# Negated score maxima turned into rows by one rounded matmul and a VectorE block mask

## The chip, the cores and the metric

The kernel runs on one core of a Trainium2 chip. The metric is device time in microseconds (us), the median of several runs. Engines in the rows: PE is TensorE's matmuls, PEld its weight loads, DVE is VectorE, ACT is ScalarE, POOL is GpSimd, SP is SyncE. PEq, ACTq and so on are the engines' sequencers.

## The reference, cut to what matters

Two layers of cross attention and feed-forward work on 2048 tokens of 128 features. The change touches the first attention alone: 8 heads, where every query looks at all 2048 context vectors of 96 features.

```python
qh = _split_heads(jnp.einsum('bnq,qi->bni', x, Wq))
kh = _split_heads(jnp.einsum('bmc,ci->bmi', context, Wk))
vh = _split_heads(jnp.einsum('bmc,ci->bmi', context, Wv))
sim = jnp.einsum('hid,hjd->hij', qh, kh) * SCALE
mean = jnp.mean(sim, axis=-1, keepdims=True)
sim = (sim - mean) * ATTN_MATRIX_SCALE + mean
attn = jax.nn.softmax(sim, axis=-1)
out = jnp.einsum('hij,hjd->hid', attn, vh)
```

The mean is the same for all keys of a query, so the softmax is that of 1.5 times the scaled scores. A softmax may have any one number subtracted from all scores of a query; the kernel takes the query's largest score, found by a cheaper matmul.

## The kernel before

The kernel is one program with one instruction stream for each engine, ordered by hand; engines wait for each other by semaphores. Each engine takes its own instructions in order.

**Blocks.** The attention works in 32 blocks, 8 heads by 4 groups of 512 queries. Heads 0 to 6 run in a hardware loop over one head's code (four blocks), head 7 has its own copy of that code. A block has 8 slots (s = 0 to 7); a slot has two tiles of 128 keys. For each tile, TensorE makes the scores (keys by queries) in three matmuls of rounded high and low parts (`mm3`, L1088 to L1092), ScalarE takes the exponential twice, as rounded `p_hi` (L539) and full `p_f` (L545), the difference `p_lo` is taken by GpSimd in slots 0 and 1 (L417) and by VectorE in slots 2 to 7 (L850), and TensorE multiplies by the context in three more matmuls (`values`, L1144). The scores run two slots ahead of the values.

**The maxima.** In slots 0 to 5 of block i, TensorE also makes plain scores of block i + 1 (queries by keys, 16 matmuls at L1123), VectorE takes a maximum of each (L841), and in slot 5 `max_join` (L844) joins them into `neg_max`, 128 queries by 4 tiles of queries, with the sign turned. These are columns, with queries on partitions. The scores need them as a row, with queries along the free axis, since the subtraction is done by the matmul: `ctxT` has a row of ones under its 96 features (row 96), and row 96 of `q_hi` holds the negated maxima. `turn_max` (L1126), at the end of slot 5 on TensorE, makes the row by four transposes of one column each into partition 0 of the bank `Q_BANK`; `max_row` (L528), ahead of the exponentials of the next block on ScalarE, copies it to row 96 of `q_hi`. TensorE waits for that (`mrow_done`, L1228) ahead of the next block's first scores, which come behind slot 6's values. VectorE in slots 5 to 7 has `max_join`, `p_lo` for slot 6, `p_lo` for slot 7 and, behind TensorE's output matmuls (L1245), `add_head` (L853).

**The start.** ScalarE's queue loads x in four chunks. VectorE takes each chunk's row sums, means and centred rows (`ln_centre`, L784 to L786), then the sums of squares (L791), the scale, and normalizes (L800). GpSimd meanwhile writes constants (L347 to L377): the ones of `ctxT`, zeros under `q_lo`, the identity (L354, L355), `B_h`, masks, and last the selector `sel` as a sum of two tiles built by memset and affine select (L373 to L377). Then it waits for VectorE's `A_lo`, copies the first head's projection, and makes `ctxT_lo` (L390), for which it needs ScalarE's `ctxT_hi`. Block 0's maxima are made before the loop by 16 matmuls, `max_join`, `q_low` (L834), `turn_max(0)`, `max_row(0, 0)`; TensorE waits for the row before it projects block 1's queries.

Of the kernel before, what the change touches and what calls it, by code (L numbers as in the profile page):

```python
# [5 lines left out]
P = 128  # L6
# [7 lines left out]
def two_layer_xattn_ffn(nc: bass.Bass, t, out):  # L14
# [39 lines left out]
    with stack:  # L54
# [22 lines left out]
        xT_lo = sb("xT_lo", [P, N], F32R)  # L77
        eps_ln = sb("eps_ln", [P, 1])
        scratch = sb("scratch", [P, 1])
        ctxT = sb("ctxT", [C + 1, N])  # L80
        ident = sb("ident", [P, P])
        ones_col = sb("ones_col", [P, 1])

# [32 lines left out]

        att = ExitStack()
        sba = sb_in(att)
        ctxT_hi = sba("ctxT_hi", [C + 1, N], F32R)
        ctxT_lo = sba("ctxT_lo", [C + 1, N], F32R)  # L120
        ctx_k = sba("ctx_k", [P, TT, C + 1])
        ctx_hi = sba("ctx_hi", [P, TT, C + 1], F32R)
        ctx_lo = sba("ctx_lo", [P, TT, C + 1], F32R)
# [1 line left out]
        A_lo = sba("A_lo", [P, H0, C], F32R)  # L125
        Bh = sba("B_h", [C + 1, H0, D + 1])
        Acur = sba("A_current", [P, 2, C], F32R)
        q_hi = sba("q_hi", [C + 1, 2, W], F32R)
        q_lo = sba("q_lo", [C + 1, 2, W], F32R)
        mx_part = sba("max_part", [P, TC, TC])  # L130
        neg_max = sba("neg_max", [P, TC])
        o_sb = sba("o_sb", [C + 1, W])
        rden = sba("recip_den", [P, TC])
        pro = ExitStack()
# [142 lines left out]
        def chunk(ap, n):  # L277
            return ap[:, n * W:(n + 1) * W]

        def f32(ap):  # L280
            return ap.bitcast(F32)
# [9 lines left out]
        def values_bank(r):  # L291

            return 4 + r if r < 4 else 5 + (r - 4) % 3
# [44 lines left out]
        def _(pool):  # L338
            links = [0]

            def link(ins):

                links[0] += 1
                ins.then_inc(pool_chain, 1)
                pool.wait_ge(pool_chain, links[0])

            pool.memset(ctx_k[:, :, C:C + 1], 1.0).then_inc(c_ones, 1)  # L347
            pool.wait_ge(c_ones, 1)
            pool.memset(ctxT[C:C + 1, :], 1.0).then_inc(c_ones, 1)
            pool.wait_ge(c_ones, 2)  # L350
            pool.memset(f32(q_lo[C:C + 1, :, :]), 0.0).then_inc(c_rest, 1)
            pool.wait_ge(c_rest, 1)
            pool.memset(eps_ln[:], LN_EPS).then_inc(c_ones, 1)
            link(pool.memset(ident[:], 0.0))  # L354
            pool.affine_select(out=ident[:], in_=ident[:], compare_op=ALU.not_equal, fill=1.0, base=0,  # L355
                               pattern=[[-1, P]], channel_multiplier=1).then_inc(c_ident, 1)
            link(pool.memset(Bh[:], 0.0))
            pool.memset(Bh[C:C + 1, :, D:D + 1], 1.0).then_inc(B_zero, 1)
            pool.wait_ge(B_zero, 1)
# [126 lines left out]
        def _(act):  # L486
            def copy(o, i):
                return nc.scalar.activation(o, i, ACT.Copy)  # L488
# [36 lines left out]
                act.wait_ge(proj_done, n + 1)  # L525
                copy(q_hi[0:C, i % 2, :], ps[0:C, Q_BANK, :]).then_inc(qh_done, 1)

            def max_row(i, n):  # L528
                act.wait_ge(negT_done, n + 1)
                copy(q_hi[C:C + 1, i % 2, :], ps[0:1, Q_BANK, :]).then_inc(mrow_done, 1)  # L530

            def exps(i, j, first=False):

                g = i * PAIRS + j
# [16 lines left out]
            q_high(0, 0)  # L551
            copy(ctx_hi[:], ctx_k[:]).then_inc(ctx_hi_done, 1)
            load_function(ACT.Exp)
            max_row(0, 0)
            q_high(1, 1)
            act.wait_ge(B_done, 1)
            act.wait_ge(B_zero, 1)
# [4 lines left out]
            def act_body(h, last):  # L562
                for qb in range(NC):
                    i = h * NC + qb
                    more = not (last and qb == NC - 1)
                    for s in range(PAIRS):
                        if s == 6 and more:
                            max_row(qb + 1, i + 1)
                        if s == 7 and not more:
                            o_copy(i)  # L570
                        if s < 6 or more:
                            exps(*((i, s + 2) if s < 6 else (i + 1, s - 6)))
                        if last and qb and s == 3:
                            ln_square(2, qb - 1)
                        if s == 7 and not (last and qb >= NC - 2):
                            q_high(qb, i + 2)
# [195 lines left out]
        def _(dve):  # L772
# [71 lines left out]
            def max_join(read):  # L844
                dve.wait_ge(mx_read, read)
                nc.vector.tensor_reduce(neg_max[:], mx_part[:], AX, ALU.max, negate=True).then_inc(negm_done, 1)

            def p_low(i, j):
                dve.wait_ge(pf_done, i * PAIRS + j + 1)
                nc.vector.tensor_tensor(p_lo[:, j % 4, :], p_f[:, j % 2, :], f32(p_hi[:, j % 4, :]),  # L850
                                        ALU.subtract).then_inc(pl_done, 1)
# [13 lines left out]
                max_block(0, k, first=True)  # L865
            max_join(NMX)
            q_low(0, 0)

            dve.wait_ge(ld_l1, LD_L1)
            nc.vector.tensor_reduce(abs_sum[:], wt_raw[:], AX, ALU.add, apply_absolute_value=True).then_inc(abs_done, 1)  # L870
# [10 lines left out]
            def dve_body(h, last):  # L881
                for qb in range(NC):
                    i = h * NC + qb
                    more = not (last and qb == NC - 1)
                    for s in range(PAIRS):
                        for k in range(MX_FROM[s], MX_FROM[s + 1]):
                            if more:
                                max_block(i + 1, k)
                            if k == MX_FROM[s] and 0 < s < len(MX_SLOTS) - 1:
                                p_low(i, s + 1)  # L890
                        if more:
                            if s == 2:
                                q_low(qb + 1, i + 1)
                            if s == len(MX_SLOTS) - 1:
                                max_join(i * MXI + 2 * NMX)
                        if last and qb and s == 2:
                            dve.wait_ge(mx_read, NMX + i * MXI + (MX_FROM[3] if more else 0))
                            ln_centre(2, qb - 1)
                        if last and qb and s == 4:
                            ln_sums(2, qb - 1)  # L900
                        if len(MX_SLOTS) - 1 <= s < PAIRS - 1:
                            p_low(i, s + 1)
                        if s == PAIRS - 1:
                            add_head(qb, i)
# [180 lines left out]
        def _(pe):  # L1085
# [40 lines left out]
            def turn_max(n):  # L1126
                pe.wait_ge(negm_done, n + 1)
                pe.wait_ge(ql_done, n + 1)
                for k in range(TC):
                    last = nc.tensor.transpose(ps[0:1, Q_BANK, k * P:(k + 1) * P], neg_max[:, k:k + 1], ident[:])  # L1130
                last.then_inc(negT_done, 1)

            def scores(i, j):

# [27 lines left out]
            for k in range(NMX):  # L1162
# [3 lines left out]
                if k % 2:  # L1166
                    h = k // 2
                    last = mm(ps[0:C, 2 + h // 4, (h % 4) * D:(h % 4 + 1) * D], wv0[:, h, :], wo0[:, h, :], start=True, stop=True)
            last.then_inc(B_done, 1)
            turn_max(0)  # L1170
            pe.wait_ge(mrow_done, 1)
            project(1, 1)
# [80 lines left out]
            def values_rows(r):  # L1253
                if r == 7:
                    pe.wait_ge(v_copied, 5)
                for b in range(4):
                    keys = slice((4 * r + b) * M, (4 * r + b + 1) * M)
                    for half in range(2):
                        last = mm(ps[half * M:(half + 1) * M, values_bank(r), b * D:(b + 1) * D], ctxT[:, keys], wv1[:],
                                  start=True, stop=True)  # L1260
                last.then_inc(v_done, 1)

# [73 lines left out]


            for n in range(NC):
                mm(ps[:, n, :], wk1[:], chunk(ctxT, n), start=True, stop=True).then_inc(kT_done, 1)

            ln_turn(3)

# [192 lines left out]
```

## Time and profile before

| What | us |
|---|---|
| median of 3 runs | 1269.48 (1269.29 to 1274.58) |
| span of the profiled execution, first to last instruction | 1268.2 |
| TensorE busy with matmuls | 1182.9 |
| VectorE busy | 872.7 |
| ScalarE busy | 717.4 |
| GpSimd busy | 285.9 |

The profiled execution has its span alone as its own time; what lies around it is taken as the difference to the median, 1.3 us. Busy times overlap, and a busy time is no path: a matmul is shown for 0.40 us while the next one starts 0.23 us behind it.

### The profile page before, as it was taken

To read this page: it belongs to the slowest core of one execution; us is meant where nothing else is said; L and a number is where in the kernel's file an instruction comes from. 1 tells how busy PE (TensorE), PEld (TensorE's weight loads), DVE (VectorE), ACT (ScalarE), POOL (GpSimd) and SP (SyncE) were. 2 spreads that over 40 slices of the span, in tenths; PEclk is the share of its full clock that TensorE was granted. 3 is DMA by queue.
4 is the path that set the end of the run, shared out by engine and by line. 5 is a ranking of instruction groups with operands and counts; after the bars stand their busy time and mean duration, and the time that the engine had idled before them with its cause. 6 is when DMAs were issued, how large, how long until landed. Compare 5 with 4: busy or idle time off the path is not lost.

```text
span 1268.2 us, 16191 instructions
## 1 busy us (share of the span) xinstructions
PE 1182.9 (93%) x5418; PEld 886.1 (70%) x5418; DVE 872.7 (69%) x1352; ACT 717.4 (57%) x892; POOL 285.9 (23%) x181
## 2 busy tenths in 40 slices
PE   2899999999999999999999999999997899789857
PEld 2677777777777777777777777777776566567635
DVE  6676766666777666667676666676766677757588
ACT  3455556566555565665555656655565444444664
POOL 5422221332111111221111112211111000355324
PEclk9899999999999999999999999999998999879976
DMA  5000000000000000000000000000000000000001
GB/s 163 19 19 19 3 9 0 0 0 0 0 0 0 0 0 0 0 0 0 0 0 0 0 0 0 0 0 1 1 1 1 1 1 1 1 1 1 1 0 34
DMA packets 9109, 8.73 MB, mean 7 GB/s; under 512 B 3026, under 2 KB 7828, under 8 KB 8980
## 3 DMA queue, kind: packets, MB, share of 16 engines
q1 hardware_dynamic: 4756, 6.40, 1.6%
q10 hardware_dynamic: 4320, 1.90, 0.6%
q8 instruction: 19, 0.31, 0.1%
q14 instruction: 14, 0.11, 0.0%
HBM read 7.25 MB, written 1.05 MB: 7 GB/s over the span
## 4 chain that ended last, share of the span: by engine, by line
PE 82%; DVE 10%; ACT 3%; issue 3%; DMA 1%; POOL 1%; ACTq 0%; DVEq 0%; POOLq 0%
PE ps L1090 21%; PE ps L1092 20%; PE ps L1091 20%; PE ps L1123 9%; PE ps L1361 3%; PE ps L1245 2%; PE ps L1376 2%; PE ps L1097 2%; DVE max_part L841 2%; PE ps L1130 1%; DMA x_tok<-in_x_dram 1%; DVE act_lo L973 1%; DVE hidden_sq_sum L1059 1%; PE ps L1299 1%; DVE x_centred L800 1%
## 5 line engine op out<-in xcount | busy, mean ns | idle before, releaser
L539 ACT ACTIVATE p_hi<-ps 128x1024 fp32r<-128x1024 f32 x256 | 263.1, 1028 | 348.7 <-PE ps L1092 348.7
L841 DVE TENSOR_REDUCE max_part<-ps 128x1 f32<-128x512 f32 x512 | 336.7, 684 | 82.0 <-PE ps L1123 81.6
L417 POOL TENSOR_TENSOR p_lo<-p_full,p_hi 128x1024 fp32r<-128x1024 f32 x64 | 152.1, 2400 | 715.5 <-ACT p_full L545 715.5
L545 ACT ACTIVATE p_full<-ps 128x1024 f32<-128x1024 f32 x256 | 260.9, 1019 | 0.0
L850 DVE TENSOR_TENSOR p_lo<-p_full,p_hi 128x1024 fp32r<-128x1024 f32 x192 | 241.4, 1257 | 27.3 <-ACT p_full L545 27.2
L1123 PE MATMUL ps<-ctxT_hi,q_hi 96*128 96x512 f32 x512 | 204.7, 410 | 6.5 <-DVE max_part L841 5.4
L1090 PE MATMUL ps<-p_hi,ctx_hi 128*97 128x512 f32 x512 | 205.4, 401 | 1.7 <-POOL p_lo L417 1.1
L1090 PE MATMUL ps<-q_hi,ctxT_hi 97*128 97x512 f32 x512 | 206.1, 403 | 0.5 <-ACT p_full L545 0.5
L1092 PE MATMUL ps<-q_hi,ctxT_lo 97*128 97x512 f32 x512 | 202.6, 396 | 0.0
L1092 PE MATMUL ps<-p_hi,ctx_lo 128*97 128x512 f32 x512 | 202.4, 395 | 0.0
L1091 PE MATMUL ps<-q_lo,ctxT_hi 97*128 97x512 f32 x512 | 202.0, 395 | 0.0
L1091 PE MATMUL ps<-p_lo,ctx_hi 128*97 128x512 f32 x512 | 201.7, 394 | 0.0
L856 DVE RECIPROCAL recip_den<-ps 128x4 f32<-128x4 f32 x32 | 5.8, 183 | 182.9 <-PE ps L1245 182.9
L1123 PEld LDWEIGHTS ps<-ctxT_hi,q_hi 96*128 96x128 f32 x512 | 97.2, 190 | 49.0 <-DVE max_part L841 23.4
L1090 PEld LDWEIGHTS ps<-q_hi,ctxT_hi 97*128 97x128 f32 x512 | 97.4, 190 | 23.6 <-ACT p_full L545 0.6
L1091 PEld LDWEIGHTS ps<-q_lo,ctxT_hi 97*128 97x128 f32 x512 | 97.8, 191 | 22.0
L1092 PEld LDWEIGHTS ps<-q_hi,ctxT_lo 97*128 97x128 f32 x512 | 96.6, 189 | 22.7
L1092 PEld LDWEIGHTS ps<-p_hi,ctx_lo 128*97 128x97 f32 x512 | 83.0, 162 | 35.9 <-issue 0.2
L1091 PEld LDWEIGHTS ps<-p_lo,ctx_hi 128*97 128x97 f32 x512 | 84.0, 164 | 31.1
L1090 PEld LDWEIGHTS ps<-p_hi,ctx_hi 128*97 128x97 f32 x512 | 83.8, 164 | 30.2 <-issue 2.5
L973 DVE TENSOR_TENSOR act_lo<-act_full,act_hi 128x512 fp32r<-128x512 f32 x60 | 47.5, 797 | 12.6 <-ACT act_hi L488 12.4
L449 POOL TENSOR_SCALAR kT<-act_full,mask_pair 128x512 f32<-128x512 f32 x12 | 20.0, 1671 | 129.2 <-ACT act_full L488 129.2
(239 smaller groups left out, 1345.4 us busy)
## 6 DMA issues: line engine op xcount, KB each, us to landing
weight_stage<-in_w_dram SPq DMA_DIRECT2D x3, 576.0 KB, 3.7
x_tok<-in_x_dram ACTq DMA_DIRECT2D x4, 256.0 KB, 12.1
out_dram<-x_tok SPq DMA_DIRECT2D x4, 256.0 KB, 2.3
ctxT<-in_ctxT_dram SPq DMA_DIRECT2D x1, 768.0 KB, 8.7
ctx_k<-in_ctx_dram ACTq DMA_DIRECT2D x1, 768.0 KB, 11.3
wq0T<-in_wq_dram SPq DMA_DIRECT2D x1, 512.0 KB, 3.6
wo<-in_wo_dram SPq DMA_DIRECT2D x1, 512.0 KB, 10.1
wk0T<-in_wk_dram SPq DMA_DIRECT2D x1, 384.0 KB, 4.9
```

The source lines that it names most:

```text
L417: pool.tensor_tensor(p_lo[:, j % 4, :], p_f[:, j % 2, :], f32(p_hi[:, j % 4, :]), ALU.subtract).then_inc(pl_pool_done, 1)
L539: nc.scalar.activation(p_hi[:, j % 4, :], src, ACT.Exp, scale=SCORE0).then_inc(ph_done, 1)
L545: nc.scalar.activation(p_f[:, j % 2, :], src, ACT.Exp, scale=SCORE0).then_inc(pf_done, 1)
L841: nc.vector.reduce_max(mx_part[:, k // NC, k % NC:k % NC + 1], ps[:, max_bank(k, first), :], axis=AX).then_inc(mx_read, 1)
L850: nc.vector.tensor_tensor(p_lo[:, j % 4, :], p_f[:, j % 2, :], f32(p_hi[:, j % 4, :]), ALU.subtract).then_inc(pl_done, 1)
L973: nc.vector.tensor_tensor(act_lo[:, u % 4, :], act_f[:, u % 4, :], f32(act_hi[:, u % 4, :]), ALU.subtract).then_inc(lo_done, 1)
L1090: mm(o, l_hi, r_hi, start=start, stop=False)
L1091: mm(o, l_hi, r_lo, start=False, stop=False)
L1092: return mm(o, l_lo, r_hi, start=False, stop=stop)
L1097: last = nc.tensor.transpose(bank4(b)[:, k, :], src(k), ident[:])
L1123: mm(ps[:, max_bank(k, first), :], q_hi[0:C, i % 2, qt * P:(qt + 1) * P], ctxT_hi[0:C, kc * W:(kc + 1) * W], start=True, stop=True).then_i ...
L1361: last = mm(ps[:, u % 2 * 2 + b // 2, b % 2 * HP * M:(b % 2 + 1) * HP * M], qT1[rows, batch].rearrange("p r q -> p (r q)"), kT1[rows, batc ...
```

## The change

The four transposes become one matmul: `neg_max` (now of the rounded type, 128x4) is the stationary operand, and the moving operand is a rounded identity, read four times side by side, 512 columns. Each of the four output partitions then holds the maxima of one tile of queries, four times over. VectorE multiplies this by a mask of 4x512, one where the column belongs to the partition's own tile, and writes the product to rows 96 to 99 of `q_hi`; with ones in rows 96 to 99 of `ctxT`, the contraction adds them up. The contraction has 100 rows where it had 97. GpSimd makes the rounded identity and the mask, right behind the identity. On VectorE the multiply stands in slot 6, ahead of `p_lo` for slot 7; in the start it stands behind `q_low(0, 0)`, ahead of the sums of the ternary weights. Rounding the maxima changes no result beyond rounding, since the same number is subtracted above and below the fraction line.

```diff
-        ctxT = sb("ctxT", [C + 1, N])
+        ctxT = sb("ctxT", [C + TC, N])
...
-        ctxT_hi = sba("ctxT_hi", [C + 1, N], F32R)
-        ctxT_lo = sba("ctxT_lo", [C + 1, N], F32R)
+        ctxT_hi = sba("ctxT_hi", [C + TC, N], F32R)
+        ctxT_lo = sba("ctxT_lo", [C + TC, N], F32R)
...
-        q_hi = sba("q_hi", [C + 1, 2, W], F32R)
-        q_lo = sba("q_lo", [C + 1, 2, W], F32R)
+        q_hi = sba("q_hi", [C + TC, 2, W], F32R)
+        q_lo = sba("q_lo", [C + TC, 2, W], F32R)
...
-        neg_max = sba("neg_max", [P, TC])
+        neg_max = sba("neg_max", [P, TC], F32R)
+        ident_r = sba("ident_rounded", [P, P], F32R)
+        tile_mask = sba("own_query_tile", [TC, W])
...
-            pool.memset(ctxT[C:C + 1, :], 1.0).then_inc(c_ones, 1)
+            pool.memset(ctxT[C:C + TC, :], 1.0).then_inc(c_ones, 1)
...
-            pool.memset(f32(q_lo[C:C + 1, :, :]), 0.0).then_inc(c_rest, 1)
+            pool.memset(f32(q_lo[C:C + TC, :, :]), 0.0).then_inc(c_rest, 1)
...
             pool.affine_select(out=ident[:], in_=ident[:], compare_op=ALU.not_equal, fill=1.0, base=0,
                                pattern=[[-1, P]], channel_multiplier=1).then_inc(c_ident, 1)
+            pool.wait_ge(c_ident, 1)
+            pool.tensor_copy(ident_r[:], ident[:]).then_inc(c_ident, 1)
+            link(pool.memset(tile_mask[:], 1.0))
+            link(pool.affine_select(out=tile_mask[:], in_=tile_mask[:], compare_op=ALU.is_ge, fill=0.0, base=0,
+                                    pattern=[[1, W]], channel_multiplier=-P))
+            pool.affine_select(out=tile_mask[:], in_=tile_mask[:], compare_op=ALU.is_ge, fill=0.0, base=P - 1,
+                               pattern=[[-1, W]], channel_multiplier=P).then_inc(c_ident, 1)
...
-            def max_row(i, n):
-                act.wait_ge(negT_done, n + 1)
-                copy(q_hi[C:C + 1, i % 2, :], ps[0:1, Q_BANK, :]).then_inc(mrow_done, 1)
...
-            max_row(0, 0)
...
-                        if s == 6 and more:
-                            max_row(qb + 1, i + 1)
...
+            def max_rows(i, n):
+
+                dve.wait_ge(negT_done, n + 1)
+                nc.vector.tensor_tensor(q_hi[C:C + TC, i % 2, :], ps[0:TC, Q_BANK, :], tile_mask[:],
+                                        ALU.mult).then_inc(mrow_done, 1)
...
             q_low(0, 0)
+            dve.wait_ge(c_ident, 3)
+            max_rows(0, 0)
...
+                            if s == len(MX_SLOTS):
+                                max_rows(qb + 1, i + 1)
...
-                for k in range(TC):
-                    last = nc.tensor.transpose(ps[0:1, Q_BANK, k * P:(k + 1) * P], neg_max[:, k:k + 1], ident[:])
-                last.then_inc(negT_done, 1)
+                mm(ps[0:TC, Q_BANK, :].rearrange("t (a q) -> t a q", a=TC), neg_max[:],
+                   ident_r[:].unsqueeze(1).broadcast_to([P, TC, P]), start=True, stop=True).then_inc(negT_done, 1)
...
+            pe.wait_ge(c_ident, 2)
             turn_max(0)
```

Two matmuls of the second layer read `ctxT[0:C + 1]` where they read all of `ctxT`.

## Rows read from the trace of the kernel before

**Rows 1.** The page's first part: busy us, share of the span, instructions.

```profile
PE 1182.9 (93%) x5418; PEld 886.1 (70%) x5418; DVE 872.7 (69%) x1352; ACT 717.4 (57%) x892; POOL 285.9 (23%) x181
```

**Rows 2.** Busy time in stretches: start:end, length, engines, granted clock, DMA share, GB/s.

```profile
600.00:700.00 100.00, 100.00 (x449) 75.84 (x448) 71.35 (x107) 60.23 (x67) 14.69 (x8) 1.00 0.00 0
121.00:125.00 4.00, 4.00 (x13) 2.82 (x12) 3.08 (x5) 1.94 (x2) 0.00 (x0) 0.57 0.01 5
```

**Rows 3.** Groups by line and form: busy us, mean ns | idle us before.

```profile
L1130 PE MATMUL ps<-ident,neg_max 128*1 128x128 f32 x128 | 19.6, 277 | 2.0 <-DVE q_lo L834 2.0
...
L1339 PE MATMUL ps<-ctxT,wk 97*128 97x512 f32 x8 | 3.6, 592 | 0.0
...
L834 DVE TENSOR_TENSOR q_lo<-ps,q_hi 96x512 fp32r<-96x512 f32 x32 | 21.6, 677 | 0.0
```

**Rows 4.** Timeline, TensorE around one turn: start us, duration us, engine, line.

```profile
615.35 0.60 PE L1130 MATMUL ps<-ident,neg_max 128*1 128x128 f32 x4
...
615.68 0.16 PEld L1090 LDWEIGHTS ps<-p_hi,ctx_hi 128*97 128x97 f32 x1
615.71 0.48 PE L1090 MATMUL ps<-p_hi,ctx_hi 128*97 128x512 f32 x1
...
616.03 0.40 PE L1091 MATMUL ps<-p_lo,ctx_hi 128*97 128x512 f32 x1
...
616.26 0.39 PE L1092 MATMUL ps<-p_hi,ctx_lo 128*97 128x512 f32 x1
...
616.96 0.19 PEld L1090 LDWEIGHTS ps<-q_hi,ctxT_hi 97*128 97x128 f32 x1
...
618.36 0.16 PEld L1090 LDWEIGHTS ps<-p_hi,ctx_hi 128*97 128x97 f32 x1
```

**Rows 5.** Timeline, VectorE and ScalarE around the same turn.

```profile
614.29 1.23 DVE L850 TENSOR_TENSOR p_lo<-p_full,p_hi 128x1024 fp32r<-128x1024 f32 x1
...
616.13 0.59 ACT L488 ACTIVATE q_hi<-ps 1x512 fp32r<-1x512 f32 x1
616.14 1.23 DVE L850 TENSOR_TENSOR p_lo<-p_full,p_hi 128x1024 fp32r<-128x1024 f32 x1 [0.62 <-ACT p_full L545]
```

**Rows 6.** The chain of waits, first 45 us: start us, us, what.

```profile
2.40 14.06 DMA x_tok<-in_x_dram
...
18.10 2.37 DVE row_var L791 x4
```

**Rows 7.** Timeline, GpSimd and VectorE in the start.

```profile
10.44 1.16 POOL L375 TENSOR_SCALAR_AFFINE_SELECT sel_lo_rows<-sel_lo_rows 48x1024 f32<-48x1024 f32 x1
11.68 2.33 POOL L377 TENSOR_TENSOR sel<-sel_hi_rows,sel_lo_rows 48x1024 fp32r<-48x1024 f32 x1
...
13.77 0.28 DVE L785 TENSOR_SCALAR row_mean<-row_sum 128x4 f32<-128x4 f32 x1
...
15.40 0.17 DVE L785 TENSOR_SCALAR row_mean<-row_sum 128x4 f32<-128x4 f32 x1
...
16.48 0.69 DVE L784 TENSOR_REDUCE row_sum<-x_tok 128x4 f32<-128x512 f32 x1 [0.19 <-DMA x_tok<-in_x_dram]
```

**Rows 8.** Groups by line and form, GpSimd.

```profile
L373 POOL MEMSET sel_hi_rows<- 48x1024 f32 x1 | 0.9, 945 | 0.0
...
L401 POOL CAST wq_hi<-weight_stage 128x128 fp32r<-128x128 f32 x1 | 0.3, 306 | 0.0
```

**Rows 9.** Timeline, the first turn, ahead of the loop.

```profile
43.39 1.01 PE L1130 MATMUL ps<-ident,neg_max 128*1 128x128 f32 x4 [1.96 <-DVE q_lo L834]
...
44.44 0.58 ACT L488 ACTIVATE q_hi<-ps 1x512 fp32r<-1x512 f32 x1 [9.80 <-PE ps L1130]
...
46.05 0.63 PE L1092 MATMUL ps<-xT_hi,A_current 128*96 128x512 f32 x1
```

**Rows 10.** Timeline, VectorE and GpSimd while the chunks are normalized.

```profile
22.70 4.56 POOL L390 TENSOR_TENSOR ctxT_lo<-ctxT,ctxT_hi 97x2048 fp32r<-97x2048 f32 x1 [0.34 <-ACT ctxT_hi L488]
...
22.82 4.99 DVE L800 TENSOR_TENSOR x_centred<-x_centred,row_scale 128x512 f32<-128x512 f32 x1
```

More of the change, by code:

```diff
@@ L1258, in values_rows @@
                     for half in range(2):
-                        last = mm(ps[half * M:(half + 1) * M, values_bank(r), b * D:(b + 1) * D], ctxT[:, keys], wv1[:],
+                        last = mm(ps[half * M:(half + 1) * M, values_bank(r), b * D:(b + 1) * D], ctxT[0:C + 1, keys], wv1[:],
                                   start=True, stop=True)
@@ L1338, in _ @@
             for n in range(NC):
-                mm(ps[:, n, :], wk1[:], chunk(ctxT, n), start=True, stop=True).then_inc(kT_done, 1)
+                mm(ps[:, n, :], wk1[:], chunk(ctxT[0:C + 1, :], n), start=True, stop=True).then_inc(kT_done, 1)
             ln_turn(3)
```

## The prediction

> **What bounds the kernel now.** I read the page first: TensorE is busy for 93% of the span [rows 1]. A busy share is an average over stages, so the next view is the busy time in stretches. In 100 us out of the middle of the attention loop TensorE has no idle time at all, at a granted clock of 1.00 (the 2.4 GHz level), while VectorE is busy for 71 us and ScalarE for 60 us [rows 2]. There the price of an edit is the TensorE time that it adds or takes away; work on the other two engines costs nothing as long as it ends before TensorE asks for it. Then I followed the chain of waits over the first 45 us, where TensorE mostly waits. It runs through the arrival of the last chunk of x at 16.46 and then straight through VectorE's layer-norm steps up to the row variances [rows 6]. There a delay of VectorE is a delay of everything.
>
> **The four transposes become one matmul.** The by-form list has 128 transposes, 4 for each of 32 blocks, of 277 ns each [rows 3]. That duration is no price, since matmuls overlap; the price is the distance between starts. The four start at 615.35, the next matmul at 615.71, the one behind it at 616.03 [rows 4]. So turn and follower hold TensorE for 0.68 us. Part of that is the follower's weight load, which starts only at 615.68: four short transposes can't cover it. Every other 512-column matmul of the loop starts 0.23 after the one before (616.03 to 616.26). The new matmul has 512 columns of a rounded type, like these, so turn and follower should take 2 x 0.233 = 0.465 us, and the weight load goes under it. Saved: 0.21 us per block. All 31 blocks with a turn in the loop look alike in the timeline: 31 x 0.21 = **6.5 us**. Bounds for the new matmul: no 512-column row is under 0.23. The dearest is the unrounded one at L1339: 592 ns for each of 8 records, two for each matmul [rows 3], so 1.2 us at most. Its operands are plain fp32, the new ones are rounded, so I take 0.233.
>
> The Trainium skill, "TensorE: Matmul & The Clock Gate", section "Back-to-back issue gap", puts the isolated gap at N/2.4 + 2.5 ns, 216 ns for 512 columns. By that the saving would be 0.68 - 0.43 = 0.25 us per block and the total 1.2 us better than mine; the traced distance is 0.23, and I keep it.
>
> **The copy leaves ScalarE, a multiply comes to VectorE.** ScalarE loses 0.59 us per block (616.13) [rows 5]. It gains nothing by it: its next work is the exponentials of the next block's first scores, which TensorE has yet to compute. VectorE gains one operation of 4x512 from PSUM. No such row exists; the nearest is q_lo (L834), PSUM and SBUF in, rounded type out, 512 elements, 677 ns [rows 3]. A floor is the 0.17 of VectorE's small operations [rows 7], a ceiling the 1.23 of a 1024-element p_lo [rows 5]. I take 0.68. When does it run? The new matmul starts at the turn and ends some 0.40 later; VectorE has finished p_lo for slot 6 at 614.29 + 1.23 = 615.52 [rows 5], so it is waiting. The rows are then there at 0.40 + 0.05 + 0.68 + 0.05 = 1.18 us after the turn's start. Who waits: TensorE, ahead of the next block's first scores. Their weight load starts 1.61 after the turn now (616.96 - 615.35), and 1.40 when the turn is 0.21 shorter [rows 4]. Slack 0.22. Now the copy ends at 616.72 and the load starts at 616.96 [rows 4, 5], so a like margin of 0.24 holds already. Queued behind the multiply on VectorE is p_lo for slot 7. It would run from 1.13 to 2.36 after the turn; TensorE's values matmul of slot 7 loads weights at 3.01 now (618.36), at 2.80 then. Slack 0.4. What covers both is the six values matmuls of slot 6; without that cover each microsecond would be paid 31 times. Cost: 0.
>
> **Three more rows in the tiles.** Partitions run in parallel: no cost in the copies, memsets and contractions. The code of the later stages is only sliced back to the old shape.
>
> **The first turn.** It stands on the chain, at the lower clock level: 4 transposes 1.01 us, copy 0.58 us [rows 9]. A 512-column matmul there takes 0.63 [rows 9] and the multiply 0.68: **-0.3 us**. The sums of the ternary weights move behind the multiply, 1.5 us later; their matmul stands behind the first two pairs of scores, twelve matmuls of 0.4 us at that clock, which cover it.
>
> **GpSimd's new constants.** This is the term that is easy to cost at nothing. Between the identity and its later constants GpSimd gets a cast of 128x128 (0.31 [rows 8]), a memset of 4x512 (half of 0.94 [rows 8]) and two affine selects of 4x512 (half of 1.16 each [rows 7]), with three hand-overs of 0.08: together 2.2 us. GpSimd is idle from 14.0 until A_lo, so its own later work isn't late. But what now ends at 14.01, the sum that makes sel (11.68 + 2.33) [rows 7], moves to about 13.9 to 16.2, and that is where VectorE centres the chunks of x. The trace shows what then happens: the small row_mean operation at 13.77 took 0.28 in place of 0.17 and ended just after GpSimd's sum did [rows 7]; and the layer norm's multiply L800 took 4.99 us, where q_lo of the same 512 elements takes 0.68 [rows 3], from just after GpSimd's ctxT_lo began to just after it ended [rows 10]. A VectorE operation with SBUF operands stands still while GpSimd's two-input sum runs. If the sum gets in first, chunk 1 is centred some 2.1 us later than now; if VectorE gets in once before it, chunk 2's row_mean waits instead, 1.5 us. VectorE had only 0.19 to spare before the last chunk (16.48) [rows 7], and behind it the chain is unbroken [rows 6]. So the start gets **1.8 us** longer; bounds 0 (the two miss each other) and 2.6 (all of GpSimd's new work, a little dearer than halves).
>
> The Trainium skill, "SBUF — State Buffer", section "Who interferes with whom", says that the pair of ports shared by the two engines goes to whichever instruction starts first, for its whole length, and counts any GpSimd instruction that reads SBUF. By it the affine select before the sum would hold VectorE too, and the loss lies nearer 2.3 us; no row here shows VectorE waiting for an affine select.
>
> **Sum:** -6.5 - 0.3 + 1.8 = -5.0 us. The profiled execution has a span of 1268.2, 1.3 us under the median of the runs, 1269.48; I keep that difference. 1269.48 - 5.0 = **1264.5 us**, -0.4%. About 0.5%, 6.3 us, is what a measurement of this kernel can tell from no change, so this counts as no change, if just.
>
> **The rivals.**
> - *The start costs nothing.* For it: GpSimd idles long after its constants, and DMA arrival moves from run to run. Against it: 0.19 of slack. Time 1269.5 - 6.8 = 1262.7, faster by a hair over 0.5%. A little clock luck leads here too: a stretch such as 121 to 125, at a mean clock of 0.57 [rows 2], costs 4 x 0.43 = 1.7 us and may come or go when things shift. Chance 0.33.
> - *The max rows come late.* Place: TensorE's wait ahead of the next block's first scores. Slack 0.22, so a stall begins when the multiply takes over 0.90 us; at 1.06 it eats the whole gain (0.16 x 31 = 5 us); at its ceiling of 1.23 the stall is 0.33, 31 times = 10 us, and the time 1274.7; a late start of VectorE of another 0.05 leads to 1276.3, slower by over 0.5%. (The new matmul at L1339's price would end there too.) Against it: L834 has the same form and takes 0.68 at each of its 32 uses. Chance 0.08.
> - *The change doesn't shorten the turn:* the matmul with a repeated operand reads slower, about 0.45 us. Then 0.45 + 0.23 is what the turn takes now, and the time is 1269.5 - 0.3 + 1.8 = 1271. No row has such an operand. Chance 0.05.
>
> **How the numbers follow.** Forecast 0.54, first rival 0.33, second 0.08, third 0.05. Faster 0.33; within 0.5% 0.54 + 0.05 = 0.59; slower 0.08. The range runs from 1260.8 (first rival with the clock stretch gone) to 1268.5 (start 2.6, a new clock stretch of 1.7, and 0.05 of stall per block); it leaves out the second and third rivals, and some of the tails.
>
> **What would show it.** Right: one matmul per turn, the follower's weight load under it, and each loop block 0.21 shorter; the multiply near 0.68 with no wait of TensorE for it; GpSimd's sum for sel ending near 16 and a VectorE operation at 13.8 to 17 stretched to about 2 us; the row variances ending near 22. Wrong: turns 0.45 us long, TensorE idle behind the multiply in each block, or row variances that still end at 20.48 [rows 6].

## The result and the profile after

The changed kernel takes 1268.59 us (median of 20 runs, 1264.72 to 1271.88), the kernel before 1271.95 in the same comparison (20 runs, 1268.92 to 1274.58): ratio 0.9978, interval 0.9969 to 0.9987. That is a gain of 0.2%, 2.8 us (1.7 to 3.9) by the ratio, 3.4 by the two medians, inside the 0.5% that the prediction counts as no change. The forecast was a gain of 5.0. The median of the kernel before was also 2.5 us higher than that of the three runs the prediction started from.

The page's first part, answering to [rows 1]:

```profile
PE 1180.4 (93%) x5322; PEld 880.3 (69%) x5322; DVE 896.7 (71%) x1384; ACT 698.9 (55%) x860; POOL 287.5 (23%) x185
```

96 matmuls are gone, three for each of 32 turns, and 32 operations moved from ScalarE to VectorE. The span is 1267.8 against 1268.2, which looks like nothing at all. I therefore cut both spans at the first and at the last turn of the timeline (b1 is an experiment below: the code of before, plus constants that nothing reads):

| us | before | after | b1 |
|---|---|---|---|
| start to first turn | 43.39 | 45.03 | 44.96 |
| first to last turn, 31 blocks | 884.46 | 878.10 | 884.84 |
| last turn to the end | 340.35 | 344.67 | 343.30 |

The last part is 3 us longer in b1 than in before although its code is the same, so one profile can't tell a few us there. What the change does must be read from the other two parts; of the 6.4 us by which the middle part is shorter, 1.7 belong to one block in which the clock was low in the trace of before and not in this one (the last section). So I read the rest from block to block. From the timeline of before, one turn and the next:

```profile
587.14 0.60 PE L1130 MATMUL ps<-ident,neg_max 128*1 128x128 f32 x4
615.35 0.60 PE L1130 MATMUL ps<-ident,neg_max 128*1 128x128 f32 x4
```

The same in the timeline of after, with what surrounds the second turn, answering to [rows 4, 5] (start us, duration us, engine, line; in brackets the idle time ahead and what ended it):

```profile
584.18 0.39 PE L1141 MATMUL ps<-ident_rounded,neg_max 128*4 128x512 f32 x1
...
611.17 1.22 DVE L858 TENSOR_TENSOR p_lo<-p_full,p_hi 128x1024 fp32r<-128x1024 f32 x1
...
612.24 0.39 PE L1141 MATMUL ps<-ident_rounded,neg_max 128*4 128x512 f32 x1
...
612.45 0.16 PEld L1102 LDWEIGHTS ps<-p_hi,ctx_hi 128*97 128x97 f32 x1 [0.36 <-DVE p_lo L858]
612.47 0.45 PE L1102 MATMUL ps<-p_hi,ctx_hi 128*97 128x512 f32 x1
...
612.67 0.68 DVE L853 TENSOR_TENSOR q_hi<-ps,own_query_tile 4x512 fp32r<-4x512 f32 x1 [0.27 <-PE ps L1141]
612.76 0.40 PE L1103 MATMUL ps<-p_lo,ctx_hi 128*97 128x512 f32 x1
...
613.70 0.19 PEld L1102 LDWEIGHTS ps<-q_hi,ctxT_hi 100*128 100x128 f32 x1
```

A block takes 28.06 us (612.24 - 584.18) where it took 28.21; the medians of the 31 blocks differ by 0.145. The turn itself lasts 0.23 (612.24 to 612.47), as forecast. The follower takes 0.29 (to 612.76), not 0.23: its weight load does not go under the turn, as each other load of this stretch goes under the matmul ahead of it, but starts at 612.45, 0.06 after VectorE's p_lo of slot 6 has ended (611.17 + 1.22 = 612.39). In the loop TensorE never waits for the masked rows: they are written at 613.35, and the load that needs them comes at 613.70.

The list of waits, weight loads (what waited, for what; us in total, times, longest):

```profile
PEld ps L1102 <- DVE p_lo L858: 10.1, 28, 0.4
```

28 times 0.36: the 28 blocks of the hardware loop. Most of the 0.36 lies under the turn itself; what TensorE loses is the 0.06 to 0.07 by which the follower is longer than 0.23. (In the three turns of head 7, turn and follower take 0.57 to 0.59.) The follower reads `p_hi`, not `p_lo`: in the program the wait for `p_lo` (`pe.wait_ge(*low_count(i, s))`) stands ahead of all six values matmuls of the slot. Whether a wait placed behind the follower would do as well as an earlier `p_lo`, no run here shows.

The start, answering to [rows 7]:

```profile
13.52 2.33 POOL L386 TENSOR_TENSOR sel<-sel_hi_rows,sel_lo_rows 48x1024 fp32r<-48x1024 f32 x1
13.74 2.14 DVE L787 TENSOR_SCALAR row_mean<-row_sum 128x4 f32<-128x4 f32 x1
...
19.57 2.46 DVE L793 TENSOR_REDUCE row_var<-squares 128x4 f32<-128x512 f32 x4
```

GpSimd's sum for sel runs 13.52 to 15.85, 1.84 later than it did, and the small row_mean, 0.17 us by itself, stands from 13.74 to 15.88. The row variances end at 22.03 in place of 20.48 [rows 6]: 1.55 us later in this pair of profiles. In the profiles of the experiments below they end at 20.71 to 20.91 where the constants aren't there or stand late (b2, c1, c3, c7), and at 21.02 to 22.04 where they stand early (b1, c2, c4, c5, c6). By the medians of all eleven that is 1.2, not 1.55; the trace of before was the earliest of its kind. The first turn, answering to [rows 9]:

```profile
45.03 0.40 PE L1141 MATMUL ps<-ident_rounded,neg_max 128*4 128x512 f32 x1 [1.97 <-DVE q_lo L836]
45.54 0.68 DVE L853 TENSOR_TENSOR q_hi<-ps,own_query_tile 4x512 fp32r<-4x512 f32 x1 [0.66 <-PE ps L1141]
...
46.28 0.74 PE L1102 MATMUL ps<-xT_hi,A_current 128*96 128x512 f32 x1 [0.85 <-DVE q_hi L853]
```

From turn to projection 1.25 us; before, 1.69 (43.39 to 45.08): -0.44. But the two turns ran at different clocks. In the trace of before the granted clock had fallen to 0.50 (the 1.2 GHz level) at 43.00 to 44.50; in that of after it was still 1.00 (2.4 GHz) from 44.50 to 45.50. The code of before at a clock of 1.00 from 42.50 to 44.50 is in the trace of b2, an experiment below; here the projection of before, and then b2's turn and projection:

```profile
45.08 0.74 PE L1090 MATMUL ps<-xT_hi,A_current 128*96 128x512 f32 x1 [0.67 <-ACT q_hi L488]
```

```profile
43.06 0.60 PE L1132 MATMUL ps<-ident,neg_max 128*1 128x128 f32 x4 [1.96 <-DVE q_lo L834]
...
44.33 0.54 PE L1092 MATMUL ps<-xT_hi,A_current 128*96 128x512 f32 x1 [0.68 <-ACT q_hi L488]
```

That is 1.27 against 1.25: at equal clock the change wins 0.02 here, and the rest of the 0.44 is the clock. The sum of the three for this pair of profiles is -0.145 x 31 - 0.44 + 1.55 = -3.4 us; with 0.02 and 1.2 for the last two it is -3.3. Both lie inside the interval of the ratio.

### The profile page after: what moved, and what is told of

Its sections match the earlier page's. It is cut to its first block, busy times and chain, and to the rows that moved or that the text cites. A ratio compares the mean times of both kernels' runs of the same rounds, so it can differ in the third digit from the quotient of the medians.

```text
span 1267.8 us, 15997 instructions
## 1 busy us (share of the span) xinstructions
PE 1180.4 (93%) x5322; PEld 880.3 (69%) x5322; DVE 896.7 (71%) x1384; ACT 698.9 (55%) x860; POOL 287.5 (23%) x185
## 4 chain that ended last, share of the span: by engine, by line
PE 83%; DVE 10%; ACT 3%; issue 2%; DMA 1%; POOL 1%; DVEq 0%; ACTq 0%
PE ps L1102 21%; PE ps L1104 20%; PE ps L1103 20%; PE ps L1135 9%; PE ps L1373 3%; PE ps L1257 2%; PE ps L1388 2%; DVE max_part L843 2%; PE ps L1109 1%; DMA x_tok<-in_x_dram 1%; DVE act_lo L985 1%; PE ps L1311 1%; DVE x_centred L802 1%; DVE hidden_sq_sum L1071 1%; ACT x_centred L497 1%
## 5 line engine op out<-in xcount | busy, mean ns | idle before, releaser
L1102 PE MATMUL ps<-q_hi,ctxT_hi 100*128 100x512 f32 x512 | 206.0, 402 | 0.5 <-DVE threshold L888 0.5
L1104 PE MATMUL ps<-q_hi,ctxT_lo 100*128 100x512 f32 x512 | 203.1, 397 | 0.0
L1103 PE MATMUL ps<-q_lo,ctxT_hi 100*128 100x512 f32 x512 | 202.5, 395 | 0.0
L1102 PEld LDWEIGHTS ps<-q_hi,ctxT_hi 100*128 100x128 f32 x512 | 97.4, 190 | 23.4 <-issue 0.6
L1103 PEld LDWEIGHTS ps<-q_lo,ctxT_hi 100*128 100x128 f32 x512 | 97.7, 191 | 22.2
L1104 PEld LDWEIGHTS ps<-q_hi,ctxT_lo 100*128 100x128 f32 x512 | 96.7, 189 | 22.6
```

Of the source, the lines that this page charges most:

```text
L1102: mm(o, l_hi, r_hi, start=start, stop=False)
L1103: mm(o, l_hi, r_lo, start=False, stop=False)
L1104: return mm(o, l_lo, r_hi, start=False, stop=stop)
```

## The experiments

Ratios are to the kernel before, timed on the same chip. Experiments marked "single run" have one time beside their profile; what is said of them rests on the trace. In the expectations "the kernel after" is the changed kernel.

**c2: p_lo of slot 6 ahead of the last maximum and the join.** If that p_lo holds the follower, it has only to end earlier.

```diff
                             if k == MX_FROM[s] and 0 < s < len(MX_SLOTS) - 1:
                                 p_low(i, s + 1)
+                        if s == len(MX_SLOTS) - 1:
+                            p_low(i, s + 1)
...
-                        if len(MX_SLOTS) - 1 <= s < PAIRS - 1:
+                        if len(MX_SLOTS) <= s < PAIRS - 1:
                             p_low(i, s + 1)
```

> VectorE takes p_lo of slot 6 ahead of the last maximum and the join. Theory 'p_lo 6': behind the new turn, the next matmul's weight load waits for that p_lo and starts 0.21 us after the turn, so turn and follower take 0.53 us and not 0.465. Then here the load starts with the turn, turn and follower take 0.46 to 0.48, a block 28.00 us and not 28.07, the kernel 2 us less than the changed one: ratio 0.9962. The join is late by up to 1.2 us then and has some 0.05 us left before the turn; if that is not enough, the turn itself waits and up to all of it is lost again. Rival 'narrow weights or repeated operand': the follower is late whatever p_lo does, a block stays at 28.07, ratio 0.9978.

1264.75 us (6 runs, 1262.31 to 1266.54), ratio 0.9937 [0.9920, 0.9955]. Its timeline around one turn:

```profile
583.37 0.40 PE L1143 MATMUL ps<-ident_rounded,neg_max 128*4 128x512 f32 x1
...
608.90 1.22 DVE L858 TENSOR_TENSOR p_lo<-p_full,p_hi 128x1024 fp32r<-128x1024 f32 x1
...
611.35 0.40 PE L1143 MATMUL ps<-ident_rounded,neg_max 128*4 128x512 f32 x1
611.35 0.16 PEld L1104 LDWEIGHTS ps<-p_hi,ctx_hi 128*97 128x97 f32 x1
611.58 0.40 PE L1104 MATMUL ps<-p_hi,ctx_hi 128*97 128x512 f32 x1
```

Now the load goes under the turn (both at 611.35), the follower comes 0.23 behind and is followed 0.23 later (611.81), and the block takes 27.98, others in the middle of the loop 27.97 to 28.01. Against before that is 0.22 a block, what the prediction had expected (0.21). The wait for VectorE's p_lo is gone from the list of waits. The expectation feared a late join, and in two blocks of head 7 the turn does wait for it: they take 29.27 and 29.32 in place of 29.16 and 29.20. The time fell by more than expected: the ratio is below the 0.9962 that was on record, and the medians differ by 3.8 us, of which the blocks explain 2.2 (the third, which differs by its clock, left out). The first turn came 0.66 earlier than in the profile of after (44.37), though the row variances end at 22.03 in both; why stays open.

**c4: 128 columns of maxima in place of 4** (single run), the added ones set to zero by one more GpSimd operation. The rival was that a load behind a stationary operand of four columns is slow.

```diff
-        neg_max = sba("neg_max", [P, TC], F32R)
+        neg_max = sba("neg_max", [P, P], F32R)
...
-                mm(ps[0:TC, Q_BANK, :].rearrange("t (a q) -> t a q", a=TC), neg_max[:],
+                mm(ps[:, Q_BANK, :].rearrange("t (a q) -> t a q", a=TC), neg_max[:],
```

> The stationary operand of the turn is padded from 4 to 128 columns with zeros. Theory 'p_lo 6': nothing changes in the loop, the follower's weight load still starts 0.21 us after the turn and a block takes 28.07 us. Rival 'narrow weights': the switch between 4 and 97 columns costs the 0.06 us, the follower starts 0.235 after the turn and a block takes 28.00.

```profile
613.19 0.39 PE L1142 MATMUL ps<-ident_rounded,neg_max 128*128 128x512 f32 x1
613.42 0.16 PEld L1103 LDWEIGHTS ps<-p_hi,ctx_hi 128*97 128x97 f32 x1 [0.27 <-DVE p_lo L859]
```

1266.49 us. The load waits for p_lo as in after, and blocks in the middle of the loop take 28.06 to 28.11, none the 28.00 of the rival. The number of columns is not the cause.

**c6: the identity written out four times** (single run), 512 columns, in place of 128 read four times.

```diff
-        ident_r = sba("ident_rounded", [P, P], F32R)
+        ident_r = sba("ident_rounded", [P, TC, P], F32R)
...
-                   ident_r[:].unsqueeze(1).broadcast_to([P, TC, P]), start=True, stop=True).then_inc(negT_done, 1)
+                   ident_r[:], start=True, stop=True).then_inc(negT_done, 1)
```

> The moving operand of the turn is a written-out identity of 512 columns, not one of 128 read four times. Theory 'p_lo 6': nothing changes in the loop, follower 0.295 us after the turn, a block 28.07 us; the start is later still, since GpSimd's cast has 512 columns and not 128 (some 0.4 us more ahead of its sum). Rival 'repeated operand': follower 0.235 after the turn, a block 28.00.

```profile
611.41 0.39 PE L1141 MATMUL ps<-ident_rounded,neg_max 128*4 128x512 f32 x1
611.63 0.16 PEld L1102 LDWEIGHTS ps<-p_hi,ctx_hi 128*97 128x97 f32 x1 [0.36 <-DVE p_lo L858]
```

1267.33 us, blocks of 28.07. The repeated operand costs nothing. The other half of the expectation misses: the start does not come later, its row variances end at 21.92 (the last section shows why).

**b2: the kernel before with the early p_lo** (single run; the edit of c2).

> The kernel before, with its four transposes, and p_lo of slot 6 ahead of the last maximum and the join on VectorE. Theory (in the kernel before the follower is held by the four transposes' own weight loads and the follower's, and p_lo of slot 6, which ends 0.17 us into the turn, is hidden behind them): turn and follower stay at 0.67 to 0.68 us and the blocks within 0.02 us of 28.21; the early p_lo is worth something only with the one matmul. Rival (p_lo of slot 6 holds the follower there too): turn and follower fall to 0.60 or less and the blocks to 28.14 or less.

```profile
612.15 1.22 DVE L850 TENSOR_TENSOR p_lo<-p_full,p_hi 128x1024 fp32r<-128x1024 f32 x1
...
614.60 0.60 PE L1132 MATMUL ps<-ident,neg_max 128*1 128x128 f32 x4
...
614.93 0.16 PEld L1092 LDWEIGHTS ps<-p_hi,ctx_hi 128*97 128x97 f32 x1
614.95 0.48 PE L1092 MATMUL ps<-p_hi,ctx_hi 128*97 128x512 f32 x1
```

1272.12 us beside 1273.61 for one run of before. p_lo ends at 613.37, 1.2 us ahead of the turn, and yet the load starts 0.33 into the turn, as it did [rows 4]; blocks take 28.23. So in the kernel before it was the four transposes that held the follower, and p_lo was hidden behind them. The change uncovered it.

**c5: the multiply done twice** (single run), the first time into a spare tile that nothing reads, to find the slack of the max rows.

```diff
                 dve.wait_ge(negT_done, n + 1)
+                nc.vector.tensor_tensor(spare[C:C + TC, :], ps[0:TC, Q_BANK, :], tile_mask[:], ALU.mult)
                 nc.vector.tensor_tensor(q_hi[C:C + TC, i % 2, :], ps[0:TC, Q_BANK, :], tile_mask[:],
```

> The kernel after, with the masking multiply done a second time into a spare tile that nothing reads, behind the first: VectorE gets 0.68 us more in each block ahead of p_lo of slot 7. Theory (p_lo of slot 7 had a slack of about 0.4 us ahead of slot 7's values matmul): TensorE idles ahead of that matmul for 0.2 to 0.4 us in each block, blocks of 28.3 to 28.4, 7 to 11 us more in all. Rival (VectorE's margin behind the multiply is larger than 0.7 us): blocks stay at 28.07 and the time within 2 us of the kernel after.

```profile
614.47 0.39 PE L1143 MATMUL ps<-ident_rounded,neg_max 128*4 128x512 f32 x1
...
615.51 0.67 DVE L855 TENSOR_TENSOR q_hi<-ps,own_query_tile 4x512 fp32r<-4x512 f32 x1
...
616.21 1.23 DVE L860 TENSOR_TENSOR p_lo<-p_full,p_hi 128x1024 fp32r<-128x1024 f32 x1
616.23 0.19 PEld L1104 LDWEIGHTS ps<-q_hi,ctxT_hi 100*128 100x128 f32 x1 [0.36 <-DVE q_hi L855]
```

1272.40 us; blocks of 28.20, 0.13 more than after. Both expectations miss. The place is another than I expected: TensorE waits for the rows (13.0 us of its weight loads' time in 32 waits, the first turn's 1.8 among them), not for p_lo of slot 7. And the multiply that counts starts 1.04 after the turn in place of 0.43, 0.61 later, which costs 0.13: the rows had a slack of about 0.48, where the prediction gave them 0.22. In after they are there at 613.35, 0.35 ahead of their weight load: 0.07 earlier after the turn than forecast, and the load is 0.06 later. The rest, some 0.13, is that the prediction measured to the start of the weight load, and the load runs 0.23 ahead of its matmul (613.70, and the matmul at 613.93), so that a part of its delay costs nothing. The start of c5, too, has the code of after, and its row variances end at 21.02 instead of 22.03: x came 0.5 us earlier (row sum at 12.52, not 13.02), VectorE centred chunk 1 ahead of the sum for sel, and chunk 2's row_mean took 1.28. So what the early constants cost depends on when x arrives.

**b1: the constants alone** (single run): the rounded identity and the mask are added to the kernel before at the place where the changed kernel builds them, and nothing reads them.

> The kernel before, with the rounded identity and the block mask built by GpSimd at the place where the kernel after builds them, and used by nothing. Theory (the constants alone lengthen the start): sel's sum starts near 13.5 in place of 11.68, the row_mean at 13.8 takes about 2.1 us in place of 0.28, row variances end near 22.0 in place of 20.48, the first turn comes 1.5 us later (44.9 in place of 43.39), blocks stay 28.21. Rival (the late start of the kernel after comes from its other edits, such as the larger memsets or tiles, or from a later arrival of x): row variances end within 0.4 of 20.48.

```profile
13.52 2.33 POOL L386 TENSOR_TENSOR sel<-sel_hi_rows,sel_lo_rows 48x1024 fp32r<-48x1024 f32 x1
13.71 2.17 DVE L794 TENSOR_SCALAR row_mean<-row_sum 128x4 f32<-128x4 f32 x1
...
19.58 2.46 DVE L800 TENSOR_REDUCE row_var<-squares 128x4 f32<-128x512 f32 x4
```

1274.81 us. The same rows as in after, to 0.03 us; variances end at 22.04, the first turn stands at 44.96 (before 43.39), and blocks take 28.23. Nothing else of the change is needed to lengthen the start.

**c1: the constants late.** In the changed kernel the same lines stand behind `ctx_lo` at the end of GpSimd's constants.

```diff
-            pool.wait_ge(c_ident, 1)
-            pool.tensor_copy(ident_r[:], ident[:]).then_inc(c_ident, 1)
-            link(pool.memset(tile_mask[:], 1.0))
...
             pool.tensor_tensor(ctx_lo[:], ctx_k[:], f32(ctx_hi[:]), ALU.subtract).then_inc(ctx_lo_done, 1)
+            pool.wait_ge(c_ident, 1)
+            pool.tensor_copy(ident_r[:], ident[:]).then_inc(c_ident, 1)
+            link(pool.memset(tile_mask[:], 1.0))
...
```

> GpSimd's three new constants stand behind ctx_lo instead of behind the identity. Theory 'shared port': VectorE's row_mean of chunk 1 waits for GpSimd's two-input sum only because the constants move that sum; then the sum for sel ends at 14.0 again, the small row_mean takes 0.28 us and not 2.14, the row variances end at 20.5 and not 22.0, and the kernel is 1.5 us faster than the changed one: ratio to the kernel before 0.9966 where the changed one has 0.9978. Rival 'the start is later for another reason' (code size, arrival of x): the row variances still end near 22.0 and the ratio stays 0.9978. Loop blocks stay at 28.07 us by both.

```profile
11.62 2.33 POOL L379 TENSOR_TENSOR sel<-sel_hi_rows,sel_lo_rows 48x1024 fp32r<-48x1024 f32 x1
13.75 0.23 DVE L787 TENSOR_SCALAR row_mean<-row_sum 128x4 f32<-128x4 f32 x1
...
18.38 2.46 DVE L793 TENSOR_REDUCE row_var<-squares 128x4 f32<-128x512 f32 x4
```

1267.33 us (7 runs, 1264.30 to 1267.97), ratio 0.9958 [0.9942, 0.9974]. The sum ends at 13.95, 0.20 after row_mean has begun, row_mean takes 0.23, and the first turn stands at 43.84, 1.19 earlier than in after. The last chunk of x came 0.36 later here than in the trace of before (its row sum starts at 16.84, there at 16.48 [rows 7]), which is why it isn't 1.55. Blocks stay at 28.07.

**c3: both repairs**, the edits of c1 and c2 together.

> The kernel after with both repairs: the new constants behind ctxT_lo on GpSimd, and p_lo of slot 6 ahead of the last maximum on VectorE. Theory (two separate losses, a start of 1.2 to 1.6 us and 0.08 us in each of 31 blocks): the two add up. Blocks of 27.98 us, turn and follower 0.465, sel's sum starting near 11.6, row_mean near 13.8 under 0.3 us, row variances ending at 20.5 to 20.9; 1.2 us under the kernel with p_lo first alone and 2.6 under the one with late constants alone, ratio to before 0.992 to 0.993. Rival (what is won in the start is lost again further on, as TensorE then waits for something else ahead of the loop): time equal to that with p_lo first alone, ratio 0.994, with the first turn less than 0.8 us earlier.

1264.18 us (5 runs, 1263.81 to 1266.13), ratio 0.9942 [0.9928, 0.9955]. In the trace both gains are there and add up: first turn at 43.27, 1.10 ahead of c2's 44.37; blocks of 27.98. From the first turn to the last it takes 877.22, c2 877.40, so the loop gives nothing back. In the times c3 is 3.2 us under c1 (2.6 expected) but only 0.6 under c2 (1.2 expected), the ratio is the 0.994 of the rival, and the intervals of c2 and c3 cover each other. That the gains add up is therefore shown by the traces alone; by them the rival's condition (a first turn less than 0.8 earlier) is not met.

**c7: both repairs, and ctxT_lo held back** on GpSimd until VectorE has normalized the chunks of x. This has nothing to do with the change. It tests the reading of [rows 10] on which the prediction rested its view of the start.

```diff
             pool.wait_ge(ctx_hi_done, 1)
+            pool.wait_ge(ln_n, NC)
             pool.tensor_tensor(ctxT_lo[:], ctxT[:], f32(ctxT_hi[:]), ALU.subtract).then_inc(ctx_lo_done, 1)
```

> As the kernel with both repairs, and GpSimd begins ctxT_lo only when VectorE has normalized all chunks of x. Theory (VectorE's multiplies with operands in SBUF stand still while GpSimd's two-input operation runs): the four normalizing multiplies take 0.7 us each, 2.8 in all in place of about 6.9, the transposes behind them and the first turn come about 4 us earlier, and the time is 4 us less than that of the kernel with both repairs, ratio to before about 0.989. Rival 1 (the 4.99 us of that multiply were not GpSimd's doing): it keeps its 4.99 and the time doesn't move. Rival 2 (ctxT_lo, now ending near 29, or the constants behind it are late for the first scores): the multiplies shrink, but the loop starts less than 1 us earlier, and the time gains less than 1 us.

The four normalizing multiplies in the timeline of c3, and then of c7:

```profile
21.97 6.87 DVE L802 TENSOR_TENSOR x_centred<-x_centred,row_scale 128x512 f32<-128x512 f32 x4
```

```profile
21.85 2.56 DVE L803 TENSOR_TENSOR x_centred<-x_centred,row_scale 128x512 f32<-128x512 f32 x4
...
24.57 4.56 POOL L393 TENSOR_TENSOR ctxT_lo<-ctxT,ctxT_hi 100x2048 fp32r<-100x2048 f32 x1 [1.90 <-DVE x_centred L803]
...
38.88 0.39 PE L1144 MATMUL ps<-ident_rounded,neg_max 128*4 128x512 f32 x1 [1.97 <-DVE q_lo L837]
```

1259.69 us (5 runs, 1256.83 to 1262.72), ratio 0.9904 [0.9885, 0.9922]: the fastest version here, 1.0% under before. 6.87 us become 2.56, the first turn comes at 38.88 in place of 43.27, 4.39 us earlier, and the median falls by 4.5 against c3. What is won in the start arrives at the end.

## Why the prediction was wrong, point by point

**Four transposes become one matmul: the step that failed**, and in it the words "the weight load goes under it". The turn cost 0.23 as priced, but the follower's load waits for p_lo of slot 6, turn and follower take 0.52 to 0.53, not 0.465, and 31 blocks at 0.145 give 4.5 us, not 6.5. The prediction had the number in hand: it worked out that p_lo of slot 6 ends at 615.52, and the turn started at 615.35 [rows 4, 5]. It used this only to say that VectorE would be waiting. Its question "Who waits" was put for the masked rows and for p_lo of slot 7, not for this one: slot 6's values wait for it right behind the turn. Behind four transposes the load starts 0.33 into the turn in any case, later than p_lo's end at 0.17; behind one matmul it could have started with the turn. c2 gives the missing part back, and b2 shows that it was covered before.

**The multiply.** 0.68, measured 0.682 at each of 32; TensorE never waits for its rows in the loop. Cost 0, as said. The slack was sized too small, 0.22 against about 0.48 (c5), half of the difference because it was taken to the start of the load.

**Three more rows.** The weight loads of `q_hi` take 0.19 with 100 rows as with 97 [rows 4]: no cost, as said.

**The first turn.** -0.44 for -0.3 looks right, but by luck. The term rested on a low clock on both sides (1.01 for the transposes, 0.63 for the new matmul). In after the turn ran at the higher level, and its matmul takes 0.40; at that level the old code takes 1.27 (b2) and the new one 1.25. The change itself is worth 0.02 there.

**GpSimd's constants.** In the profile of after the mechanism came as told: sum for sel at 13.5 to 15.9 (forecast 13.9 to 16.2), a VectorE operation stretched to 2.14, variances at 22.03 (forecast "near 22"). Price 1.55 for 1.8. b1 and c1 pin it to the constants' place. Its size is less sure: over all profiles it is 1.2, and with an early x (c5) the variances end only 0.54 later than in before. The first rival, a start that costs nothing, is part of the truth in such a run.

The Trainium skill, "SBUF — State Buffer", section "Who interferes with whom", says that a VectorE tensor_scalar, row_mean's kind, can use the pair of ports shared with GpSimd, and is then locked out for the length of a GpSimd instruction that took it first; the trace agrees with 13.74 + 2.14 = 15.88 against 13.52 + 2.33 = 15.85. The 2.3 us of loss that the prediction drew from it were not reached; that an affine select holds VectorE as well, c6 shows below, with 0.44 in place of 0.17.

**The base.** The prediction started from 1269.48, the median of three runs, which are among the 20 timed with the result (median 1271.95): two of them are the second and third lowest, the other is the highest. The gain of 3.4 us from the trace on that base would have been 1266.1, inside the range. So the measured 1268.59, 0.1 above the range, is made of a gain 1.6 us smaller and a base 2.5 us higher. (The low end of that range, 1260.8, is 1261.0 by its own terms, 1269.5 - 6.8 - 1.7.) That the base would move by half the size of the forecast gain, the prediction did not count in.

**The rivals.** The start cost something; the max rows weren't late; the repeated operand is read at full pace (c6). What was true was not on the list: a wait behind the turn that takes the place of part of the one removed.

## What to carry to other kernels

When a stretch of the bounding engine is made shorter, list everything that the next instruction waits for, with the time at which each ends, and not only the thing that was removed: the second-latest becomes the price. A slack that is measured to the start of a weight load is a little small: a load that came 0.21 late cost 0.06 (after), and one that came 0.29 late lengthened the block by 0.13 (c5). Compare stretches of two traces only at the same granted clock. Constants have a place in time: built where the engine idles anyway, the same constants let the loop begin 1.1 to 1.2 us earlier (c3 against c2, c1 against after).

## What the runs showed of the hardware

GpSimd and VectorE hold each other up in both directions. In c6 the constants run a little later, and VectorE gets in ahead of the sum for sel (timeline):

```profile
13.14 1.16 POOL L384 TENSOR_SCALAR_AFFINE_SELECT sel_lo_rows<-sel_lo_rows 48x1024 f32<-48x1024 f32 x1
...
13.89 0.44 DVE L787 TENSOR_SCALAR row_mean<-row_sum 128x4 f32<-128x4 f32 x1
14.37 0.69 DVE L788 TENSOR_TENSOR x_centred<-x_tok,row_mean 128x512 f32<-128x512 f32 x1
14.39 2.87 POOL L386 TENSOR_TENSOR sel<-sel_hi_rows,sel_lo_rows 48x1024 fp32r<-48x1024 f32 x1
...
15.84 1.45 DVE L787 TENSOR_SCALAR row_mean<-row_sum 128x4 f32<-128x4 f32 x1
```

The first row_mean takes 0.44 and ends at 14.33, as the affine select does (14.30); the sum takes 2.87 in place of 2.33, the centring having begun 0.02 ahead of it; and chunk 2's row_mean takes 1.45, the case that the prediction had put at 1.5. The same order in c4 and c5 gives sums of 2.94 and 2.87. The row sums, reductions, keep their 0.69 beside both: in c6 they start at 13.17, under the select, and at 15.12, under the sum.

A stall can be followed by a low clock in one kernel's profile and not in the next. In the hardware loop's first pass, at about 118 us, TensorE once idles some 1.6 us ahead of a maximum. VectorE is late there with the maximum before it, and the rows of c2 show what it does:

```profile
115.25 2.68 POOL L412 TENSOR_TENSOR expert_weights<-weight_stage,expert_weights 128x1152 fp32r<-128x1152 f32 x1
115.45 3.56 DVE L858 TENSOR_TENSOR p_lo<-p_full,p_hi 128x1024 fp32r<-128x1024 f32 x1
```

A p_lo of 1.22 takes 3.56 and ends 1.08 after GpSimd's sum (115.25 + 2.68 = 117.93): by its timing the hold of the start once more, inside the loop. It stands in all eleven traces (3.54 to 3.60, and 3.12 to 3.16 in a block on either side). No run moves that sum away, so what it costs isn't shown.

Stretches of c2 and then of c1 (length, engines, granted clock, DMA share, GB/s):

```profile
118.00:120.00 2.00, 0.39 (x2) 0.30 (x2) 2.00 (x3) 0.00 (x0) 0.00 (x0) 1.00 0.48 143
...
122.00:124.00 2.00, 2.00 (x6) 1.36 (x6) 1.81 (x4) 0.86 (x1) 0.00 (x0) 0.50 0.00 0
```

```profile
118.00:120.00 2.00, 0.41 (x3) 0.36 (x3) 2.00 (x3) 0.00 (x0) 0.00 (x0) 1.00 0.51 147
...
122.00:124.00 2.00, 2.00 (x10) 1.57 (x9) 2.00 (x4) 0.77 (x1) 0.00 (x0) 1.00 0.01 4
```

After the same idle time the clock drops to 0.50, the lower level (1.2 GHz), in c2, and stays at 1.00 in c1: that block takes 31.43 in c2 and 29.96 in c1. The kernel before, b1, b2, c2, c3, c4 and c7 show the drop; after, c1, c5 and c6 don't; what decides it stays open. With the last part of the span, which took 340.3 to 344.7 us, this is why no single profile of this kernel can show a change of 3 us by its span, while the distance from one turn to the next agrees to 0.02 between traces of the same loop (28.21 in before, 28.23 in b1).
